# The angle's tangent as the cosine times a sigmoid, and a new order of ScalarE's steps

## The edit

- The tangent. Before, ACT takes ln(1 + c) and ln(1 - c), POOL subtracts them and ACT takes tanh of a quarter of the difference. After, POOL squares c, ACT takes ln(1 - c²) and then sigmoid of minus half of that, and POOL multiplies the result by c. The intermediate tile has 6 slots instead of 2.
- DVE clips a batch in one instruction instead of two, sums the key mass of a pair in one instead of two, and adds the bias of a pair of values in one.
- The normalisation of group `it + 2` goes from DVE to ACT, which needs a shift that DVE works out.
- ACT's steps are put elsewhere: the powers of pairs 2 and 3 move from the end of the iteration into the next iteration's batch steps, that of pair 0 behind them; the arctangents of pairs 2 and 3 from units 7 and 9 to units 8 and 11. POOL's bias addition is done for the next group, behind the squares.

```diff
+SLOTS = 6
-        STEPS_AT = [[], [("logs", 0)], [("logs", 1)],
-                    [("logs", 2), ("set", SIG_ATAN), ("tanh", 0)],
-                    [("atan", 0), ("set", LN_EXP), ("logs", 3)],
-                    [("ln", 0), ("logs", 4)], [("exp", 0), ("logs", 5)], [("logs", 6)]]
-        ANGLES_AT = {-1: (1, "tanh"), 1: (2, "tanh"), 3: (3, "tanh"), 5: (1, "atan"), 7: (2, "atan"), 9: (3, "atan")}
-        POWERS = [(1, "ln"), (1, "exp"), (2, "ln"), (3, "ln"), (2, "exp"), (3, "exp")]
-        MASS_AT = {0: 1, 1: 2, 3: 3}
+        STEPS_AT = {0: [("logs", 0), ("ln", 2)],
+                    1: [("exp", 2), ("logs", 1)],
+                    2: [("ln", 3)],
+                    3: [("logs", 2), ("exp", 3)],
+                    4: [("logs", 3), ("set", SIG_ATAN), ("half", 0)],
+                    5: [], 6: [],
+                    7: [("atan", 0), ("set", LN_EXP), ("logs", 4), ("logs", 5)]}
+        ANGLES_AT = {-1: (1, "half"), 1: (2, "half"), 3: (3, "half"),
+                     5: (1, "atan"), 8: (2, "atan"), 11: (3, "atan")}
+        MASS_AT = {0: 1, 2: 2, 4: 3}
+        MASS_U_AT = {5: 0, 6: 1}
+        X1_AT = 6
-        OUT_ON_DVE = {0, 1}
+        OUT_ON_DVE = {0, 1, 2}
 # POOL
-            def difference(g, s):
-                pool.wait_ge(ln_ready, g * G + s + 1)
-                pool.tensor_tensor(sc[0:S, s, :], lnp[0:S, s % 2, :], sc[0:S, s, :], ALU.subtract).then_inc(x_ready, 1)
+            def square(g, s):
+                pool.wait_ge(clip_ready, g * G + s + 1)
+                if s >= SLOTS:
+                    pool.wait_ge(tan_ready, g * G + s - SLOTS + 1)
+                pool.tensor_tensor(half[0:S, s % SLOTS, :], sc[0:S, s, :], sc[0:S, s, :], ALU.mult).then_inc(square_ready, 1)
+            def tangent(g, k):
+                pool.wait_ge(half_ready, g * HV + k + 1)
+                for s in (2 * k, 2 * k + 1):
+                    pool.tensor_tensor(sc[0:S, s, :], sc[0:S, s, :], half[0:S, s % SLOTS, :], ALU.mult
+                                       ).then_inc(tan_ready, 1)
-            def add_bias(it):
-                pool.wait_ge(hr_loaded, 32 * (it + 1))
+            def add_bias(g, before_it):
+                pool.wait_ge(hr_loaded, 32 * (g + 1))
+                if before_it:
+                    pool.wait_ge(x2_ready, NR * g)
             def body(it, before, now):
+                out_, score, proj = 0 in now, 1 in now, 2 in now
                 for s in range(G):
-                    if 0 in now and s in MASS_AT:
+                    if out_ and s in MASS_AT:
                         scale_values(it, MASS_AT[s])
-                    if 0 in now and s == 4:
-                        add_bias(it)
-                    if 1 in now and s:
-                        difference(it + 1, s - 1)
-                if 1 in now:
-                    difference(it + 1, G - 1)
-                for u in range(4 if 2 in now else 0):
+                    if score and s == 5:
+                        tangent(it + 1, 0)
+                    if score:
+                        square(it + 1, s)
+                if score:
+                    add_bias(it + 1, out_)
+                for u in range(4 if proj else 0):
                     q_heads(it + 2, u)
-                if 1 in now:
-                    scale_values(it + 1, 0)
+                for k in range(1, HV) if score else ():
+                    tangent(it + 1, k)
+                    if k == 1:
+                        scale_values(it + 1, 0)
 # ACT
-            def logs(it, s):
-                act.wait_ge(clip_ready, it * 2 * G + 2 * s + 2)
-                if s >= 2:
-                    act.wait_ge(x_ready, it * G + s - 1)
-                act.activation(lnp[0:S, s % 2, :], sc[0:S, s, :], ACT.Ln, bias=1.0)
-                act.activation(sc[0:S, s, :], sc[0:S, s, :], ACT.Ln, bias=1.0, scale=-1.0).then_inc(ln_ready, 1)
+            def logs(g, s):
+                act.wait_ge(square_ready, g * G + s + 1)
+                act.activation(half[0:S, s % SLOTS, :], half[0:S, s % SLOTS, :], ACT.Ln, bias=1.0, scale=-1.0
+                               ).then_inc(ln_ready, 1)
+            def normalise1(g):
+                act.wait_ge(shift1_ready, g + 1)
+                for t in range(NR):
+                    act.activation(x1[:, t, :], h_in[:, t, :], ACT.Identity, bias=shift1[:, t:t + 1],
+                                   scale=rstd1[:, t:t + 1]).then_inc(x1_ready, 1)
-                if step == "tanh":
-                    act.wait_ge(x_ready, g * G + 2 * k + 2)
-                    act.activation(two(k), two(k), ACT.Tanh, scale=0.25).then_inc(tanh_ready, 1)
+                if step == "half":
+                    act.wait_ge(ln_ready, g * G + 2 * k + 2)
+                    at = half[0:S, 2 * k % SLOTS:2 * k % SLOTS + 2, :]
+                    act.activation(at, at, ACT.Sigmoid, scale=-0.5).then_inc(half_ready, 1)
                 else:
-                    act.wait_ge(tanh_ready, g * HV + k + 1)
+                    act.wait_ge(tan_ready, g * G + 2 * k + 2)
                     act.activation(two(k), two(k), ACT.Arctan).then_inc(atan_ready, 1)
...
+                    for n in (6, 7):
+                        logs(it + 1, n)
...
-                    for k, step in POWERS:
-                        power(it + 1, k, step)
+                    for step in ("ln", "exp"):
+                        power(it + 1, 1, step)
 # DVE, body
-                    if score:
-                        clip(it + 1, s, 0)
+                    if score:
+                        clip(it + 1, s)
+                    if proj and s == 0:
+                        moments1(it + 2)
+                    if proj and s == 2:
+                        shift(it + 2)
                     if out_:
                         head_out(it, s)
-                    if score:
-                        clip(it + 1, s, 1)
...
-                    if proj and s == 6:
-                        normalise(x1, h_in, mv1, rstd1, mv1_ready, rstd1_ready, it + 2, x1_ready)
```

More of the change, by code:

```diff
@@ L699, in transformer @@
         rstd1, rstd2 = sb("rstd1", NR), sb("rstd2", NR)
+        shift1 = sb("shift1", NR)
         qT, kT = sb("qT", CK, 2, TG), sb("kT", CK, TG)
@@ L708, in transformer @@
         sc = sb("scores", G, SC)
-        lnp = sb("ln_one_plus_cos", 2, SC)
+        half = sb("half_angle", SLOTS, SC)
         mass = sb("key_mass", 2, 2 * NH)
@@ L731, in transformer @@
         s_done, clip_ready = sem("s_done"), sem("clip_ready")
-        ln_ready, x_ready = sem("ln_ready"), sem("x_ready")
-        tanh_ready, atan_ready = sem("tanh_ready"), sem("atan_ready")
+        square_ready, ln_ready, half_ready = sem("square_ready"), sem("ln_ready"), sem("half_ready")
+        tan_ready, atan_ready = sem("tan_ready"), sem("atan_ready")
+        shift1_ready = sem("shift1_ready")
         ln_g, a_ready = sem("ln_g"), sem("a_ready")
@@ L768, in transformer @@
         K_AT = {1: (4, 5), 2: (6, 7)}
-        MASS_U_AT = {5: 0, 6: 1}
-        OUT_ON_DVE = {0, 1}
+        OUT_ON_DVE = {0, 1, 2}
         V_AT = {4: 0, 5: 1, 6: 2, 7: 3}
@@ L1007, in body @@
                 for s in range(G):
-                    if 0 in now and s not in OUT_ON_DVE:
+                    if out_ and s not in OUT_ON_DVE:
                         weighted_out(it, s)
-                    if s == 2 and 2 in now:
+                    if s == 1 and proj:
                         rstd(rstd1, mv1, mv1_ready, it + 2, rstd1_ready, rstd_order(it, 1))
-                    for step, n in STEPS_AT[s] if 1 in now else ():
-                        if step == "logs":
+                    for step, n in STEPS_AT[s]:
+                        if step == "logs" and score:
                             logs(it + 1, n)
-                        elif step == "set":
+                        elif step == "set" and score:
                             act.preload_act_table_set(n)
-                        elif step in ("tanh", "atan"):
+                        elif step in ("half", "atan") and score:
                             angle(it + 1, n, step)
-                        else:
-                            power(it + 1, n, step)
-                    if 0 in now and s:
+                        elif step in ("ln", "exp") and out_:
+                            power(it, n, step)
+                    if s == X1_AT and proj:
+                        normalise1(it + 2)
+                    if out_ and s > 0:
                         out_turned(it, s - 1)
-                if 1 in now:
-                    logs(it + 1, G - 1)
-                if 0 in now:
+                if out_:
                     out_turned(it, G - 1)
-                    if 2 not in now:
+                if score:
+                    for step in ("ln", "exp"):
+                        power(it + 1, 0, step)
+                    for n in (6, 7):
+                        logs(it + 1, n)
+                if out_:
+                    if not proj:
```

(53 more changed lines are left out.)

## The computation

```python
qkv = x @ w_qkv.T + b_qkv
q = _l2norm(to_heads(q)); k = _l2norm(to_heads(k))
cos = jnp.einsum('bhsd,bhtd->bhst', q, k)
g_dist = jnp.arccos(jnp.clip(cos, -1.0 + EPS, 1.0 - EPS))
attn_score = (1.0 + g_dist) ** (-3.2)
n_r = jnp.sum(attn_score, axis=-1)
n_c = jnp.sum(attn_score, axis=-2)
k_tilde = (n_r ** -1)[..., :, None] * attn_score * (n_c ** -1)[..., None, :]
probs = k_tilde / jnp.maximum(jnp.sum(k_tilde, axis=-1, keepdims=True), 1e-12)
out = jnp.einsum('bhst,bhtd->bhsd', probs, v)
```

## Baseline

| what | value |
| --- | --- |
| time, median of 3 runs (lowest, highest) | 1051.14 us (1050.93, 1056.18) |
| the profiled execution: its own time, span of its profile | 1063.24 us, 1061.4 us |
| granted TensorE clock, mean | 0.897 of full speed |
| busy: PE, DVE, ACT, POOL | 841.7, 650.2, 669.0, 346.7 us |
| chain that ended last: PE, ACT, DVE, issue, POOL | 38%, 19%, 18%, 7%, 0% |

### Its profile

One profiled execution on the slowest core, in us unless ns is written; L12 is line 12 of the kernel. 1 busy time (PEld: TensorE's weight loads), 2 busy tenths in 40 slices (PEclk: granted clock), 3 DMA queues, 4 the chain that ended last, 5 costly groups with the idle time before them and its releaser, 6 DMA issues.

```text
span 1061.4 us, 17750 instructions
## 1 busy us (share of the span) xinstructions
PE 841.7 (79%) x6706; PEld 641.8 (60%) x6706; DVE 650.2 (61%) x1432; ACT 669.0 (63%) x752; POOL 346.7 (33%) x255
## 2 busy tenths in 40 slices
PE   5979545573579888988898889888888998798797
PEld 4844223342456766766676658665865686586686
DVE  0565642543875776677766766875677577665552
ACT  1212012699977886798578957895788689757120
POOL 3033230552462064206421741264037304600100
PEclk9989666697599999999999999999989999988889
DMA  9630002000001001000000001001000000100000
GB/s 305 252 103 1 0 11 91 1 30 1 1 5 56 1 27 31 31 2 27 30 30 3 27 30 31 2 27 31 31 1 27 30 1 2 56 1 1 26 2 25
DMA packets 23310, 36.92 MB, mean 35 GB/s; under 512 B 1424, under 2 KB 20496, under 8 KB 23104
## 3 DMA queue, kind: packets, MB, share of 16 engines
q1 hardware_dynamic: 21344, 29.40, 8.3%
q0 software_dynamic: 1888, 6.36, 1.9%
HBM read 30.05 MB, written 10.75 MB: 38 GB/s over the span
## 4 chain that ended last, share of the span: by engine, by line
PE 38%; ACT 19%; DVE 18%; issue 7%; DVEq 1%; DMA 0%; POOL 0%; ACTq 0%; SPq 0%
PE ps L1334 12%; PE ps L1298 7%; PE ps L1347 6%; PE ps L1389 5%; DVE key_mass L1155 5%; ACT scores L986 3%; ACT ln_one_plus_cos L939 3%; DVE h_in L1093 3%; DVE scores L1121 3%; ACT scores L970 2%; ACT scores L940 2%; ACT scores L989 2%; PE ps L1252 2%; DVE stats L1056 1%; PE ps L1285 1%
## 5 line engine op out<-in xcount | busy, mean ns | idle before, releaser
L883 POOL TENSOR_TENSOR scores<-ln_one_plus_cos,scores 82x1312 f32<-82x1312 f32 x64 | 190.8, 2988 | 76.8 <-ACT scores L940 76.5
L1347 PE MATMUL ps<-w_down,hidden 128*128 128x256 f32 x576 | 151.3, 418 | 11.1 <-DVE hidden L1140 7.8
L876 POOL TENSOR_TENSOR v_weighted<-v_weighted 82x256 f32<-82x256 f32 x64 | 39.2, 613 | 341.1 <-DVE v_weighted L1158 341.1
L1347 PEld LDWEIGHTS ps<-w_down,hidden 128*128 128x128 f32 x576 | 117.4, 211 | 31.9 <-DVE hidden L1140 8.9
L1121 DVE TENSOR_SCALAR scores<-ps 82x656 f32<-82x656 f32 x128 | 105.4, 828 | 26.3 <-PE ps L1271 26.2
L1155 DVE TENSOR_REDUCE key_mass<-scores 82x16 f32<-82x1312 f32 x64 | 95.2, 1487 | 10.7 <-ACT scores L989 10.4
L1334 PE MATMUL ps<-x2T,w_gate_up 128*128 128x328 f32 x384 | 94.6, 328 | 7.1 <-DVE sigmoid L1137 3.6
L1371 PE MATMUL ps<-ident,outT 128*82 128x128 f32 x256 | 44.2, 300 | 68.0 <-ACT outT L1001 40.2
L939 ACT ACTIVATE ln_one_plus_cos<-scores 82x1312 f32<-82x1312 f32 x64 | 82.7, 1292 | 24.4 <-DVE scores L1121 23.5
L1334 PE MATMUL ps<-x2T_lo,w_gate_up 128*128 128x328 f32 x384 | 91.4, 319 | 5.4 <-DVE x2T_lo L1086 5.4
L1334 PE MATMUL ps<-x2T,w_gate_up_lo 128*128 128x328 f32 x384 | 90.3, 316 | 0.0
(11 more groups left out here) (180 smaller groups left out, 1582.6 us busy)
## 6 DMA issues: line engine op xcount, KB each, us to landing
h_in<-tokens SPq DMA_DIRECT2D x8, 640.0 KB, 4.4
h_bias<-tokens SPq DMA_DIRECT2D x8, 640.0 KB, 4.4
out<-h SPq DMA_DIRECT2D x8, 640.0 KB, 3.4
tokens<-in_txt SPq DMA_DIRECT2D x1, 4928.0 KB, 36.4
patches<-in_patches SPq DMA_DIRECT2D x1, 2304.0 KB, 23.5
patches<-in_patches SPq DMA_DIRECT2D x1, 1536.0 KB, 16.9
h_in<-tokens SPq DMA_DIRECT2D x8, 128.0 KB, 4.3
h_bias<-tokens SPq DMA_DIRECT2D x8, 128.0 KB, 4.3
```

What stands on the lines that cost most here:

```text
L883: pool.tensor_tensor(sc[0:S, s, :], lnp[0:S, s % 2, :], sc[0:S, s, :], ALU.subtract).then_inc(x_ready, 1)
L1347: last = pe.matmul(bank(b, C), hid[:, k, ROWS[t]:ROWS[t] + P], w.d[:, k, :], start=(k == 0), stop=(k == HK - 1))
```

## Expected

DVE and ACT hold about 48 us of a 100 us iteration, PE mostly the rest. Saving 7 to 14 us over seven iterations, less a few us in the first, gave 1043 us, range 1018 to 1078 us.

## Timing with the edit

Change in run time: +6.5%.

The changed kernel takes 1125.91 us (median of 4 runs, 1125.38 to 1126.52), the kernel before 1052.89 us beside it: a ratio of 1.065, with a 95% interval of 1.0608 to 1.0691. By the two medians it is 73 us slower; their own ratio, 1.069, lies at the upper edge of the interval, and by 1.065 it is 69 us. The forecast was 1043 us.

What follows compares the result with a forecast made beforehand.

Steps and rivals of the forecast that it cites:

- The stall in the MLP: MLP stretch: POOL multiplies pairs 2 and 3 only after scaling pair 0; ACT stalls 5 us, next key mass 6 us late.
- The batch steps win this back: Batch steps: spread-out powers, no DVE normalisation, half the logarithms recover the late start; an iteration ends 1 to 2 us shorter.
- POOL's work: POOL passes twice over every score tile, 8 x 2.99 = 24 us more an iteration, in series with ACT.
- The end of the old iteration: Output projection before the change, one iteration on, ends at 722.8 us, against near 721 us after it.
- DVE loses the normalisation, 4.6 us, which stands in the chain: Before the last clips and output projection, DVE is freed of 4.6 us; ACT takes it over for an estimated 2.4 us.
- The other side: MLP stall not won back in the batch steps: 6 us lost in about six iterations, 1087 us; slower by over 0.5%: 0.33.

## Review

### Why the prediction was wrong

**The main cause.** The kernel became 73 us slower (1125.91 us against 1052.89 us) because POOL, which works in a fixed order, waits at two places of an iteration for a key mass, with work behind the wait that ACT needs and that doesn't depend on that key mass. In the MLP stretch (from PE's first gate product to its first weighted values) the tangents of pairs 2 and 3 stand behind the scaling of pair 0's values; with that scaling moved behind them, and nothing else, the kernel took 1078.36 us instead of 1125.91 us. In the batch steps the squares stand behind the scaling of the other pairs' values; with the square put first alone it took 1091.57 us. With both it took 1041.76 us, 0.9857 of before, with the same instructions. The waits that this order makes, and not the amount of work that was added, made the change slow.

**The stall in the MLP: right, and mis-sized.** The prediction had POOL scale pair 0 at 658 us, the tangents of pairs 2 and 3 up to 670 us, ACT idle for 5 us and the next key mass 6 us late. The trace has the same order of events: POOL idle for 9.5 us, ACT for 6.2 us, PE for 5.6 us. The stretch grew by 8.0 us, from 29.8 to 37.8 us. Part of the rest is TensorE's clock. The granted clock was 1.00 before PE's idle time, 0.81 over it and 0.50 behind it, which is 1.2 GHz, and the last unit's products ran at that rate (windows of the kernel after: the work before, PE's idle time, the last unit, the first down products; the granted clock is the third number from the end):

```profile
688.00:692.60 4.60, 4.11 (x28) 3.84 (x26) 2.30 (x6) 0.44 (x1) 3.94 (x3) 1.00 0.01 4
692.60:698.40 5.80, 0.28 (x2) 0.01 (x1) 0.46 (x1) 3.05 (x3) 5.80 (x3) 0.81 0.00 0
698.40:702.30 3.90, 3.65 (x12) 3.23 (x12) 1.44 (x4) 0.13 (x1) 2.62 (x1) 0.50 0.02 4
703.10:707.50 4.40, 4.40 (x12) 3.40 (x12) 0.55 (x2) 4.37 (x3) 0.00 (x0) 0.62 0.01 4
```

Twelve matmuls of the last unit took 3.65 us; before, 36 of them in a row took 5.73 us in the chain of waits, which is 1.9 us for twelve. The twelve down products behind them took 4.4 us, and 2.85 us before. So the clock has some 3.3 of the 8.0 us; with the scaling put behind the tangents it was 1.00 over the whole stretch, and the stretch took 29.5 us. The Trainium skill, "TensorE: Matmul & The Clock Gate", section "What's actually happening", says that the array runs at 1.2 GHz when it has been idle and at 2.4 GHz when busy; this trace agrees.

**"The batch steps win this back": the step that failed.** The prediction took the batch steps, from the late start, to end 1 to 2 us earlier than before, for a gain of some 8 us within them. They shrank from 57.0 to 55.0 us. The sum went by POOL's work, 42 us from the end of pair 1's power: squares 24 us, tangents 6 us, and its scaling and waits for the key mass as a lump of 12 us. In the trace that way takes 49.3 us, from 711.0 to 760.3 us: squares 18.8 us, tangents 5.9 us, and scaling and waits 24.6 us, twice the lump (POOL, from the second key mass of the batch steps on):

```profile
731.32 1.19 POOL L883 TENSOR_TENSOR v_weighted<-v_weighted 82x256 f32<-82x256 f32 x2 [8.18 <-DVE v_weighted L1206]
732.46 4.70 POOL L892 TENSOR_TENSOR half_angle<-scores 82x1312 f32<-82x1312 f32 x2
743.93 1.19 POOL L883 TENSOR_TENSOR v_weighted<-v_weighted 82x256 f32<-82x256 f32 x2 [6.76 <-DVE v_weighted L1206]
745.07 2.37 POOL L892 TENSOR_TENSOR half_angle<-scores 82x1312 f32<-82x1312 f32 x1
747.41 5.92 POOL L898 TENSOR_TENSOR scores<-scores,half_angle 82x1312 f32<-82x1312 f32 x2
753.27 7.05 POOL L892 TENSOR_TENSOR half_angle<-scores 82x1312 f32<-82x1312 f32 x3
```

The prediction let ACT go on with the first logarithm and pair 2's power at 679 us, as soon as pair 1's power was done. But the first logarithm needs the first square, and the square stands behind the scaling, which stands behind that key mass. So key mass, scaling, square, logarithm, power and the next key mass form a ring through DVE, POOL and ACT, and ACT stood idle for 9.8 us at its start. With the square ahead of the scaling alone that wait was gone and the steps took 50.2 us; with both orders they took 51.7 us. That is 5 to 7 of the 8 us that were forecast.

**The end of the old iteration: put too early.** The 722.8 us that the forecast set against its 721 us is the end of one output projection, 622.8 us, and an iteration of 100 us. In the trace the next one ends at 725.7 us, and from first gate product to first gate product the middle iterations take 101.6 to 103.0 us. By its own working the forecast should have had a larger gain still; this didn't make it wrong.

**"DVE loses the normalisation, 4.6 us, which stands in the chain": wrong as a gain.** The normalisation alone, moved to ACT in the kernel before, made it 1.0% slower (1068.0 us against 1055.81 us; 1.1% with DVE's shift put where it takes 0.18 us). Before the change ACT is the fuller engine in these steps, 46.1 us of 57.0 against 43.6 us for DVE, and the normalising, which took ACT 3.05 us and not the 2.4 us estimated, stands before a copy for which PE then waits 4.2 us, against 1.2 us before. That ACT's normalising is what costs the 1% is read from these traces, and was tried at this one place in its order. In the changed kernel, with one logarithm less for each batch, ACT has more room; what the move is worth there was not tried.

**POOL's work: a little less than counted.** A square took 2.37 us, not the 2.99 us taken from the subtraction, so 19 us were added in an iteration rather than 24 us.

**The other side.** The prediction's strongest way to be slower was this very one, a stall in the MLP that isn't won back because POOL's chain also holds the batch steps, at 1087 us. It counted 6 us for six iterations. The trace has more of it: PE's first gate product comes 12.0 us later (344.42 against 332.44 us); from there each of the next five iterations is longer by 4.6 to 7.6 us, the one after them by 12.0 us and the last by 6.7 us, 63 us in all. The MLP stretches hold 49 us of that.

**A near hit that isn't one.** With both orders changed the kernel takes 1041.76 us, close to the forecast of 1043 us. That is another kernel than the one forecast: its MLP stretch has no stall at all (29.5 us), where the forecast had 6 us lost there and 8 us won in the batch steps.

### What to carry to other kernels

When work moves to an engine that was idle, look not at how much it gets but at what stands in front of each piece in its fixed order: an engine with 44% busy time can hold the kernel if a wait that one piece needs stands before pieces that others wait for. In such an order, try what feeds the fuller engine first, and the step that waits longest last; here the two together took 84 us off. A sum that adds waits as a lump hides rings; follow one token of work through all engines until it comes back. And taking a step out of one engine's chain is a gain only where the engine that takes it over has room there.

### What the runs showed of the hardware

- DVE's shift, an instruction with two inputs in SBUF and six numbers for each partition, took 3.52 us at the median where it ran beside POOL's elementwise instructions, ending when they did (707.5 us), and 0.15 us in the changed kernel, where in the iteration traced POOL was idle beside it. The Trainium skill, "SBUF — State Buffer", section "SBUF: two separate sides", describes a port pair that DVE and GpSimd share, held by one of them for the full instruction while the other waits; this trace agrees for the two-input form. DVE's clips, which read PSUM, took 0.77 to 0.84 us throughout, beside POOL too.
- DVE's normalisation of six tiles took 4.67 us before, in the batch steps, beside POOL, and 2.03 us in the same form behind the output projection: its median was 0.40 us and its longest 3.06 us. The longest is about as long as one of POOL's instructions, 2.98 us. So DVE's busy time seems to hold waits that the profile doesn't show as waits.
- TensorE's granted clock fell to 0.50 behind 5.6 us in which PE was idle, and twelve gate and up products then took 3.65 us instead of 1.9 us.
- POOL's product of a tile with itself took 2.37 us, that of two tiles of the same shape 2.99 us. Why was not tried.
